# Order of the fill: who splits the projection weights, where the gate product stands, and first batch ahead of second

**Trace summary.** The page is one execution under the profiler, slowest core; times in us unless marked ns, Lnnn a source line. Parts: engine busy times, 40 slices in busy tenths (PEclk is TensorE's granted clock), DMA queues, the critical chain, the costliest instruction groups (busy, mean ns, idle before and its releaser), DMA issues.

```text
span 704.1 us, 10522 instructions
## 1 busy us (share of the span) xinstructions
PE 684.1 (97%) x3416; PEld 564.2 (80%) x3416; DVE 486.0 (69%) x917; ACT 314.5 (45%) x717; POOL 246.7 (35%) x211
## 2 busy tenths in 40 slices
PE   7889889999999999999999999999999999999998
PEld 5577677888888898888888888888988888888776
DVE  5789888686676768596684866767585866843633
ACT  3834484344732455233833447324652438333132
POOL 3214144241533325232452425333352423523131
PEclk8999999999999999999999999999999999999999
DMA  7224221020000210002100200002100100010000
GB/s 265 80 73 129 87 75 61 31 61 30 31 1 30 60 60 0 0 33 66 50 0 30 60 30 30 0 30 60 60 0 0 49 10 0 0 60 0 0 1 31
DMA packets 13380, 29.44 MB, mean 42 GB/s; under 512 B 1296, under 2 KB 5392, under 8 KB 13360
## 3 DMA queue, kind: packets, MB, share of 16 engines
q1 hardware_dynamic: 13360, 29.18, 12.8%
HBM read 24.92 MB, written 4.26 MB: 41 GB/s over the span
## 4 chain that ended last, share of the span: by engine, by line
PE 84%; DVE 11%; ACT 2%; issue 1%; DMA 1%; POOL 1%; SPq 0%; DVEq 0%; ACTq 0%; POOLq 0%
PE bank L980 15%; PE bank L981 15%; PE bank L982 15%; PE bank L1055 8%; PE bank L1057 8%; PE bank L1056 8%; PE bank L1099 3%; PE bank L1097 3%; PE bank L1098 3%; PE bank L1071 3%; DVE w_lo L647 2%; DVE den L757 2%; DVE act L654 1%; DVE act L657 1%; PE bank L1084 1%
## 5 line engine op out<-in xcount | busy, mean ns | idle before, releaser
L359 POOL TENSOR_TENSOR a_lo<-act,a_hi 128x512 fp32r<-128x512 f32 x119 | 156.7, 1319 | 265.2 <-ACT a_hi L451 265.2
L654 DVE SCALAR_TENSOR_TENSOR act<-act,bank 128x512 f32<-128x512 f32 x128 | 87.6, 684 | 119.2 <-ACT act L457 118.5
L451 ACT ACTIVATE a_hi<-act 128x512 fp32r<-128x512 f32 x128 | 80.9, 632 | 184.1 <-DVE act L657 184.1
L457 ACT ACTIVATE act<-bank 128x512 f32<-128x512 f32 x128 | 75.7, 592 | 105.1 <-PE bank L982 102.3
L980 PE MATMUL bank<-hT_hi,w_hi 128*128 128x512 f32 (+1 forms) x320 | 113.0, 353 | 2.8 <-DVE act L657 2.7
L981 PE MATMUL bank<-hT_lo,w_hi 128*128 128x512 f32 (+1 forms) x320 | 111.7, 349 | 0.0
L982 PE MATMUL bank<-hT_hi,w_lo 128*128 128x512 f32 (+1 forms) x320 | 111.4, 348 | 0.0
L980 PE MATMUL bank<-yT_hi,w_hi 128*128 128x512 f32 (+1 forms) x292 | 107.6, 369 | 1.9 <-DVE act L657 1.6
L981 PE MATMUL bank<-yT_lo,w_hi 128*128 128x512 f32 (+1 forms) x292 | 107.0, 366 | 0.0
L982 PE MATMUL bank<-yT_hi,w_lo 128*128 128x512 f32 (+1 forms) x292 | 107.0, 366 | 0.0
L1055 PE MATMUL bank<-a_hi,w_hi 128*128 128x512 f32 x256 | 103.7, 405 | 2.1 <-DVE a_lo L662 1.6
(11 more groups left out here) (109 smaller groups left out, 1061.3 us busy)
## 6 DMA issues: line engine op xcount, KB each, us to landing
rows<-mod_rows SPq DMA_DIRECT2D x15, 512.0 KB, 4.2
stage<-weights SPq DMA_DIRECT2D x27, 256.0 KB, 2.8
x_sb<-x SPq DMA_DIRECT2D x8, 512.0 KB, 5.2
base<-xT SPq DMA_DIRECT2D x8, 512.0 KB, 3.3
outT<-x1T SPq DMA_DIRECT2D x7, 512.0 KB, 2.6
base<-wmod SPq DMA_DIRECT2D x1, 512.0 KB, 3.8
act<-wmod SPq DMA_DIRECT2D x1, 512.0 KB, 6.4
x1T<-wmod SPq DMA_DIRECT2D x1, 512.0 KB, 8.0
```

Of the source, the lines that this page charges most:

```text
L359: pool.tensor_tensor(a_lo[:, k % NAB, :], act[:, k % NACT, :], a_hi[:, k % NAB, :].bitcast(F32), ALU.subtract).then_inc(alo_ready, 1)
L451: se.activation(a_hi[:, k % NAB, :], act[:, k % NACT, :], ACT.Copy).then_inc(ahi_ready, 1)
L457: se.activation(act[:, k % NACT, :], gt_ps[k % 2][:, :], ACT.Tanh, scale=0.25 if k % PAIRS < HT else 0.5).then_inc(th_ready, 1)
L654: ve.scalar_tensor_tensor(out=a, in0=a, scalar=1.0, in1=gt_ps[k % 2][:, :], op0=ALU.add, op1=ALU.mult).then_inc(tg_done, 1)
```

**Starting point.**

| | before |
| --- | --- |
| median of 3 runs | 706.0 us (705.95 to 707.38) |
| profiled execution, its span | 704.1 us |
| TensorE (PE) busy | 684.1 us, 97% |
| VectorE (DVE) busy | 486.0 us, 69% |
| ScalarE (ACT) busy | 314.5 us, 45% |
| GpSimd (POOL) busy | 246.7 us, 35% |
| PE busy between 14 and 18 us, granted clock | 4.00 us, 0.50 |
| PE busy between 42 and 46 us, granted clock | 2.96 us, 1.00 |

**Task.**

```python
mod = (silu(c) @ wmod).reshape(16, 6, 1, -1)        # shift, scale, gate, twice
sa, ca, ga, sb, cb, gb = (mod[:, k] for k in range(6))
ga, gb = (sign * max(abs(g), 0.25) for g in (ga, gb))
def attn(x):                                        # x: 16 batches x 256 tokens x 256
    q, k, v = split(rms(x) @ w_qkv.T, 3)
    q, k = rms(q), rms(k)
    w = exp(k)
    y = sigmoid(q) * cumsum(w * v) / (cumsum(w) + 1e-6)
    u, g = split(y @ w_swiglu.T, 2)                 # 2 x 1024
    return x + u * silu(g) @ w_out.T
def ffn(x): return (silu(x @ w_gate.T) * (x @ w_up.T)) @ w_down.T
x = x + ga * attn(layernorm(x) * (1 + ca) + sa)
x = x + gb * ffn(layernorm(x) * (1 + cb) + sb)
```

**Change tried.** The `lo` parts of the three projection chunks (0 to 2) go from GpSimd to VectorE. On TensorE the transpose of the second batch goes behind the first tile's projections, and the gate product behind the second tile's. ScalarE and VectorE finish the first batch up to its exponentials and weighted values ahead of the second batch's copies, and the splits of chunks 4 and 5 go later in both programs: on VectorE behind `y_part(0, 2)` and `y_part(0, 3)`. ScalarE's `for c in range(6, 9): split_hi(c)` and the loads stay as they were.

```diff
--- before.py
+++ after.py
@@ -418,12 +418,7 @@
                                base=0, pattern=[[-1, P]], channel_multiplier=1).then_inc(cst_made, 1)
             pool.affine_select(out=hy[:, 0, P:2 * P], in_=hy[:, 0, P:2 * P], compare_op=ALU.is_ge, fill=0.0,
                                base=0, pattern=[[1, P]], channel_multiplier=-1).then_inc(cst_made, 1)
-            for c in range(NCH_QKV):
-                if c == 1:
-                    ln1_scale(0)
-                pool.wait_ge(whi_ready, c + 1)
-                pool.tensor_tensor(w_lo[:, c * CH:(c + 1) * CH], stage[:, c % NST, :],
-                                   w_hi[:, c * CH:(c + 1) * CH].bitcast(F32), ALU.subtract).then_inc(qkvlo_ready, 1)
+            ln1_scale(0)
             rms_scale(0)
             qk_scale(0, 0)
             qk_scale(0, 1)
@@ -606,16 +601,19 @@
             h_squares(0, 0)
             hT_hi_part(0, 1)
             h_squares(0, 1)
-            for c in range(3, 6):
-                split_hi(c)
-            for t in range(3):
+            qk_out_part(0, 0)
+            qk_squares(0, 0)
+            qk_out_part(0, 1)
+            qk_squares(0, 1)
+            split_hi(3)
+            exp_part(0, 0)
+            exp_part(0, 1)
+            ww_hi_part(0, 0)
+            for t in range(TPB, TILES):
                 qk_out_part(0, t)
                 qk_squares(0, t)
-            qk_out_part(0, 3)
-            exp_part(0, 0)
-            exp_part(0, 1)
-            qk_squares(0, 3)
-            ww_hi_part(0, 0)
+            split_hi(4)
+            split_hi(5)
             den_part(0, 0)
             exp_part(0, 2)
             exp_part(0, 3)
@@ -645,7 +643,8 @@
 
                 ve.wait_ge(whi_ready, c + 1)
                 ve.tensor_tensor(w_lo[:, c * CH:(c + 1) * CH], stage[:, c % NST, :],
-                                 w_hi[:, c * CH:(c + 1) * CH].bitcast(F32), ALU.subtract).then_inc(wlo_ready, 1)
+                                 w_hi[:, c * CH:(c + 1) * CH].bitcast(F32),
+                                 ALU.subtract).then_inc(qkvlo_ready if c < NCH_QKV else wlo_ready, 1)
 
             def pair(q, k):
 
@@ -909,15 +908,20 @@
             ve.tensor_copy(tri[:, :], hy[:, 0, P:2 * P]).then_inc(cst_ready, 1)
             ve.wait_ge(cst_ready, 2)
             ln1_stats(0)
+            split_lo(0)
             ln1_h(0, 0)
+            split_lo(1)
+            split_lo(2)
+            hT_lo_part(0, 0)
             ln1_h(0, 1)
-            hT_lo_part(0, 0)
             hT_lo_part(0, 1)
             rms_prep(0)
-            for c in range(3, 6):
-                split_lo(c)
-                if c == 4:
-                    v_part(0, 0)
+            v_part(0, 0)
+            v_part(0, 1)
+            qk_args(0, 0)
+            split_lo(3)
+            wv_part(0, 0)
+            wv_part(0, 1)
 
             ve.wait_ge(gate_ps, 1)
             ve.tensor_scalar(gate_raw[:, :, :].rearrange("p m b -> p (m b)"), acc[0][:, 0:2 * KD * NBATCH],
@@ -936,21 +940,20 @@
             ve.tensor_scalar(gates_s[:, 0:KD, :], gates[:, 0:KD, :], 1.0 / 8, None, ALU.mult).then_inc(gates_ready, 1)
             ve.tensor_scalar(gates_s[:, KD:, :], gates[:, KD:, :], 0.5, None, ALU.mult).then_inc(gates_ready, 1)
             ve.wait_ge(gates_ready, 2)
-            v_part(0, 1)
-            qk_args(0, 0)
+            v_part(0, 2)
             base_part(0, 0)
             base_part(0, 1)
-            v_part(0, 2)
+            ww_lo_part(0, 0)
             v_part(0, 3)
-            wv_part(0, 0)
-            wv_part(0, 1)
             qk_args(0, 1)
-            ww_lo_part(0, 0)
             y_part(0, 0)
             y_part(0, 1)
-            y_part(0, 2)
+            rec_part(0, 2)
             yT_lo_part(0, 0)
+            y_part(0, 2, reciprocal=False)
+            split_lo(4)
             y_part(0, 3)
+            split_lo(5)
             split_lo(6)
             yT_lo_part(0, 1)
 
@@ -1229,11 +1232,13 @@
                     m = pe.matmul(up_ps[e][:, :], c_rep[:, k, e, :], wrow[0][:, k, :], start=k == 0, stop=k == KD - 1)
                 m.then_inc(rep_ps, 1)
             A(0, 0)
-            gates()
-            A(0, 1)
             wait_weights(pe, MIX0)
             pe.wait_ge(rep_ready, 2 * BPB)
             for t in range(TILES):
+                if t == 1:
+                    A(0, 1)
+                if t == 2:
+                    gates()
                 if t > 1:
                     pe.wait_ge(qk_out, t - 1)
                 Q_qk(0, t)
```

**Forecast.** Steady blocks were taken as TensorE-bound and unchanged, the first 50 us as paced by a chain through all engines. Half products 4 us later, nearly 5 with the second cumulative sum: 706.0 + 5 = 711 us, range 708.4 to 713.2.

**After the run.** Run time went up by 0.56%.

| | before | after |
| --- | --- | --- |
| median | 706.51 us (705.95 to 707.38) | 710.46 us (709.44 to 711.67) |
| ratio to before | | 1.0056, 95% interval 1.0039 to 1.0073 |
| profiled execution, its span | 704.1 us | 707.9 us |
| PE busy | 684.1 us | 684.3 us |
| DVE busy | 486.0 us | 486.0 us |

The changed kernel is 3.95 us slower by the medians, and the profiled spans differ by 3.8 us. Its four executions lie in two pairs, 709.44 and 709.66 us, 711.26 and 711.67 us; the profile is of the one that took 709.66. The difference is made before 54 us: the first product of 512 columns behind the half products starts at 53.12 us after and at 49.08 us before, 4.04 us later.

What follows compares the result with a forecast made beforehand.

Steps and rivals of the forecast that it cites:

- the sum, 706.0 + 5: Whole kernel: half products 4 us later, brought to nearly 5 by the second cumulative sum, added to 706.0 us, giving 711.
- VectorE's scale pair without GpSimd beside it: Start of the fill: two scale instructions take about 0.9 us, not 2.88; first projections start earlier, an estimated 4 us gain.
- The first cumulative sum within 1 us of where it was: Early fill: VectorE's gate arithmetic, base sums and low parts come first, so little of the front's gain lasts.
- The second cumulative sum some 0.7 us later: Fill: this sum comes some 0.7 us later than before, bringing the 4 us loss to nearly 5.
- The load of chunk 8 released at about 44.4 us: End of fill: tile 3 ends at 43.02, then splits of chunks 4 and 5, 0.68 us each, release chunk 8's load.
- Release, load, split, yT_hi, yT_lo: End of fill: load 2.8 us, split 0.55, yT_hi 0.60, yT_lo 0.69 and wakes; half products at about 49.3, not 45.30.
- TensorE idle some 3 us: End of fill: TensorE idles some 3 us during the delay; a clock halved after it could add 1 to 2 us.
- The strongest other side: Fill: full clock in first projections, y 2 us or more earlier, chunk 8 hidden: 704.5 us; faster had chance 0.06.

**Why the prediction was right.**

It forecast 711.0 us (708.4 to 713.2) where 706.0 had been measured, and slower with 0.89. The changed kernel took 710.46 us against 706.51 before. The direction and the mechanism held. That the number lies within 0.6 us is in part luck: the sum, 706.0 + 5, had 5 us of later start in it and nothing for the half clock, which it named beside as 1 to 2 us more; in the profiled execution it was 2.56 us of later start and 1.48 us of half clock.

The main cause of the slower time: ScalarE's program has the split of weight chunk 8 ahead of the second batch's `yT_hi`, and the change delays chunk 8. Its load needs the ring buffer of chunk 5, whose low split now stands behind the y of tile 3. The load started at about 43.2 us and took 2.67 us, ScalarE sat idle 2.59 us for it, and the second batch's half products started at 47.86 us in place of 45.30. With `yT_hi` alone moved ahead of the splits of chunks 7 and 8 the changed kernel took 706.65 us, with 706.70 us for the kernel before timed beside it, a ratio of 0.9998 (0.9989 to 1.0008). With the two late low splits alone, in the kernel before, it took 712.14 us. So the two late splits are enough for the loss, and it passes through ScalarE's order. That VectorE's chain is longer by these splits isn't the cause: with `yT_hi` moved up they stood where the change has them.

- **VectorE's scale pair without GpSimd beside it, 0.9 us in place of 2.88, and the projections about 4 us earlier.** Right: 0.88 us, and 13.35 us in place of 18.00. The Trainium skill, "SBUF — State Buffer", section "Who interferes with whom", states that a VectorE instruction with two inputs from SBUF contends with a GpSimd instruction that reads SBUF. By that rule this pair, which reads `hy` and `rows` from SBUF, contends with GpSimd's split, which reads SBUF too; the trace agrees, 2.88 us beside the split and 0.88 without it.
- **The first cumulative sum within 1 us of where it was.** Missed in the profiled execution: 28.80 us against 30.80, 2.0 us earlier. It held in another execution: with `yT_hi` moved up, which leaves the work ahead of this sum as it is, TensorE was at half clock for longer in the fill and the sum came at 29.99, 0.8 us earlier.
- **The second cumulative sum some 0.7 us later, which brings the loss to nearly 5.** This step failed: in the profiled execution it came 0.94 us earlier, 34.95 against 35.89, and in the one with `yT_hi` moved up 0.24 us later, 36.13.
- **The load of chunk 8 released at about 44.4 us and the half products 4 us later.** Mis-sized in the profiled execution. The 44.4 was a y of tile 3 that ended at 43.02 plus 0.68 us each for the splits of chunks 4 and 5. That y ended at 42.51 with chunk 4's split already done, as the lead at the front paid for it, and the release came at about 43.1. From there the forecast's own durations give 43.1 + 2.8 + 0.55 + 0.60 + 0.69 = 47.7 us and the wakes, where 47.86 was measured. In the execution with `yT_hi` moved up, where VectorE's order is the same and the fill had less of its lead, y ended at 43.68 and the load started at 44.36. So the forecast's release fits an execution whose clock stays at half for longer in the fill. The changed kernel's two longer executions, 711.26 and 711.67 us, had a mean clock of 0.989 and 0.990 against 0.993 in the profiled one; they have no profile, so that they went this way is likely and not shown.
- **Release, load, split, yT_hi, yT_lo.** Right in kind and in durations: a load of 2.67 us where 2.8 was taken, then 0.63, 0.49 and 0.70 us on the chain for the split of chunk 8, `yT_hi` and `yT_lo`, where 0.55, 0.60 and 0.69 were.
- **TensorE idle some 3 us, and 1 to 2 us more by a halved clock.** Right, though the sum left the clock out: idle 3.18 us, then a granted clock of 0.50, the 1.2 GHz level. From the first half product to the first product of 512 columns it was 5.26 us in place of 3.78. With 13 matmuls of no use put into the idle stretch the clock stayed at 1.00, the stall stayed, this stretch took 3.77 us, and the kernel took 709.10 us. How much of the 1.5 us reaches the end is not settled: the medians are 1.36 us apart, executions of like groups about 0.5, the profiled spans 0.8. The Trainium skill, "TensorE: Matmul & The Clock Gate", section "Part 1: The HAM clock gate", has TensorE's clock gated to 1.2 GHz by default and released by activity. The trace agrees: the clock fell while TensorE stood idle, at about 47.0 us, and was full again at about 53.8 us, with TensorE at work since 47.86.
- **The strongest other side, 704.5 us if chunk 8 landed in time.** It did not come: the y of tile 3 was 0.5 us earlier and not 2, and chunk 8 landed at 45.86, when the first batch's half products had ended at 44.7. Even with the splits of chunks 4 and 5 put back early, so that nobody waits for chunk 8, the kernel took 705.54 us, a ratio of 0.9993 (0.9984 to 1.0002): most of what the front gains is spent before the end of y.

The sum as measured: 2.56 us of later start and 1.48 us of half clock are the 4.04 us by which the first product of 512 columns starts later, beside 3.8 us between the profiled spans and 3.95 us between the medians.

Why the front's gain is worth so little: VectorE's reciprocals and products of y are serial, and the earlier start put the scale instructions of tiles 0 and 1 beside GpSimd's products and low parts, where they took 0.87 and 1.00 us in place of 0.42 and 0.51. In the changed kernel with the splits of chunks 4 and 5 put back early that is 0.94 us, and between the first cumulative sum and the y of tile 3 the lead over the kernel before shrank by 0.88 us, from 1.30 to 0.42. That the one makes the other is read from these traces; no run took GpSimd's work away from there.

**What to carry to other kernels.**

A split that frees a ring buffer belongs to the work of whoever waits for the chunk that comes into that buffer, three chunks later: before moving it behind other work, follow the ring forward, and look at what stands behind the wait in the waiting engine's program. Where a load can't be made earlier, put what doesn't need it ahead of its wait; here one line on ScalarE took back the whole loss. A stall in which TensorE's clock halves is charged twice, here 2.56 us and then 1.48 us up to the first product of 512 columns, and matmuls of no use in the stall can recover only the second part; that all of it reaches the end is not shown.

**What the runs showed of the hardware that was not expected.**

Executions of the changed kernel and its variants fall into two groups, and the mean granted clock follows them with few exceptions. The changed kernel with early splits of chunks 4 and 5 took 705.25 to 705.62 us in six executions, five of them with a mean clock of 0.997 or 0.998 and one with 0.994, and 706.53 to 707.61 in four, with 0.992 to 0.995. With 13 matmuls put into the stall four executions took 708.81 to 709.24 at 0.997, and two 710.84 and 711.17 at 0.993 and 0.992. The kernel before has no such gap: 23 executions from 705.69 to 707.59, all at 0.992 to 0.994. The profiles point at the fill. In the fill TensorE is idle while the first norm is made, and how long its clock then stays at half differs from execution to execution of the same early code: in the changed kernel from about 12.8 to 16.3 us, in the one that makes the second batch's `yT_hi` ahead of the splits of chunks 7 and 8 from about 11.1 to 18 us, with the first cumulative sum at 28.80 and 29.99 us. In the kernel before it was from about 13.9 to 20.7 us. Two windows of the changed kernel (busy us and instructions of PE, PEld, DVE, ACT and POOL, then the granted clock, DMA share and GB/s):

```profile
11.00:12.00 1.00, 0.66 (x4) 0.42 (x4) 1.00 (x3) 0.12 (x1) 0.00 (x0) 1.00 1.00 399
...
16.00:17.00 1.00, 1.00 (x9) 0.95 (x8) 0.00 (x0) 0.00 (x0) 0.00 (x0) 0.87 0.93 322
```

The same two with `yT_hi` moved up:

```profile
11.00:12.00 1.00, 0.50 (x3) 0.50 (x4) 1.00 (x4) 0.00 (x0) 0.00 (x0) 0.57 1.02 406
...
16.00:17.00 1.00, 1.00 (x4) 0.81 (x3) 0.00 (x0) 0.00 (x0) 0.00 (x0) 0.50 0.26 63
```

The clock, the third figure from the end, is 1.00 and 0.87 against 0.57 and 0.50. That this alone makes the two groups was not tested. Starts that are compared between two single profiles of this kernel carry about 1 us of this, medians of four or six executions carry it too, and durations behind a common event are the safer reading.

In the changed kernel the profile's chain of waits named ScalarE's split of chunk 7 as the releaser of chunk 8's load, which waits for VectorE's split of chunk 5; the two ended about a tenth of a microsecond apart, at about 43.1 and 43.19 us. With `yT_hi` moved up they stood apart: VectorE's split ended at 44.30, the load started at 44.36, and ScalarE's split started only at 44.99.
